# The second pass of the quantised feed-forward stage: from batch after batch to tiles of two batches in turn

## The chip, the cores and the metric

One core of one Trainium2 chip runs the whole kernel. The metric is the device time of one execution in microseconds; the kernel before takes 6087.02 us (median of 3 runs).

## The reference, cut to what matters

The program is a residual stack of four layers on x (8 batches of 512 tokens, 256 features), each with a cross attention and a feed-forward part. The change touches only the feed-forward part of the second layer, a quantised two-layer network with 1024 hidden features:

```python
def quant_act_uint8(x):
    s = max(max(x), EPS) / 255.0                 # one scale over the whole tensor
    return clip(round(x / s), 0, 255) * s, s

def quant_linear(x, w, b):                       # w: int8 per output channel, b: int32
    xq, s_in = quant_act_uint8(x)
    ...
    return einsum('btd,fd->btf', xq, wq) + bq

h = relu(quant_linear(x, w1, b1))                # 256 -> 1024
return quant_linear(h, w2, b2)                   # 1024 -> 256
```

The scale of h is a maximum over all batches and all hidden features, so no h can be rounded before all of it has been computed once. The kernel computes the hidden layer twice: a first pass for the maximum, a second pass that rounds and goes on to the output.

## The kernel before, in words

The kernel is a list of stages, each with its own semaphores and ended by a barrier over all engines (`C.end_stage()`). Inside a stage every engine has its own instruction list, written out by hand, and runs it in that order; semaphores alone tie the engines together. `quantised_stage` (L1082 to L1311) is the feed-forward part of the second layer, the fourth of the eight parts that follow each other with layer normalisations between them; its weights come with loads issued a stage earlier, so it issues no DMA of its own.

A hidden tile is (b, f): batch b of 8, chunk f of FK = 8 chunks of 128 hidden features, 512 tokens wide, kept in one of four PSUM buffers `ps_h[f % 4]`. An output tile is (b, t): token tile t of QT = 4 tiles of 128 tokens, 256 features wide, in one of two PSUM buffers `ps_o[t % 2]`.

First pass (L1181 and L1281): TensorE makes the 64 hidden tiles, VectorE reduces each to its maximum. Then VectorE makes the scales (L1186 to L1208).

Second pass, which the change rewrites, for each batch b:

- TensorE (L1294 to L1310): 8 hidden tiles of two matmuls each (L1277, 512 columns), then 4 output tiles of eight matmuls each (L1308, 256 columns), which need all 8 rounded tiles of the batch (`hq_ready`).
- ScalarE (L1246 to L1254): for each hidden tile one ReLU with scale and bias out of PSUM into one of two buffers `relu_h[f % 2]` (L1253). It may write a buffer when VectorE has rounded the tile two before (`hq_ready`).
- VectorE (L1209 to L1225): for each hidden tile one rounding into `hq[b % 2]` (L1215), then for each output tile three operations: times the scale row out of PSUM (L1219), plus the bias row (L1221), plus x (L1224), each followed by `dve.drain()`.

VectorE does all 8 roundings of a batch and then all 4 output tiles. TensorE and VectorE run the pass as a hardware loop over pairs of batches, ScalarE as one over batches.

Of the kernel before, what the change touches and what calls it, by code (L numbers as in the profile page):

```python
# [11 lines left out]
ALU = mybir.AluOpType  # L12
AX_X = mybir.AxisListType.X

P = 128
B, S, D = 8, 512, 256
QT = S // P
# [7 lines left out]
ROUND = 1.5 * 2.0 ** 23  # L25
# [1056 lines left out]
def quantised_stage(nc, C, early):  # L1082
# [3 lines left out]
    FK = F // P  # L1086
    with ExitStack() as ctx:
# [4 lines left out]
        w1T, w2T = sb("w1_int_T", [P, DK, F], BF16), sb("w2_int_T", [P, FK, D], BF16)  # L1092
# [15 lines left out]
        relu_h = sb("relu_h", [P, 2, S])  # L1108
# [30 lines left out]
        with nc.Block() as block:  # L1139
# [7 lines left out]
            @block.vector  # L1147
            def _(dve):
                dve.wait_ge(loaded, 64)
                nc.vector.tensor_copy(ident16[:], C.ident[:])  # L1150
                for wt, s, r, n in ((w1, s1, r1, FK), (w2, s2, r2, DK)):
                    nc.vector.tensor_reduce(s[:], wt[:], AX_X, ALU.max, apply_absolute_value=True)
                    dve.drain()
                    nc.vector.tensor_scalar(s[:], s[:], 1e-8, 1.0 / 127.0, ALU.max, ALU.mult)
                    dve.drain()
                    nc.vector.reciprocal(r[:], s[:])
                    dve.drain()
                for wt, wq, r, n in ((w1, w1q, r1, FK), (w2, w2q, r2, DK)):
                    for i in range(n):
                        nc.vector.tensor_scalar(wt[:, i, :], wt[:, i, :], r[:, i:i + 1], ROUND, ALU.mult, ALU.add)  # L1160
                    dve.drain()
                    nc.vector.tensor_scalar(wt[:], wt[:], -ROUND, 127.0, ALU.add, ALU.min)
                    dve.drain()
                    nc.vector.tensor_scalar(wq[:], wt[:], -128.0, None, ALU.max)
                dve.drain().then_inc(w_ready, 1)
                nc.vector.tensor_reduce(top[:], C.nT[:].rearrange("p c t -> p (c t)"), AX_X, ALU.max).then_inc(top_ready, 1)
                dve.wait_ge(top_reduced, 1)
                largest_to_scale(dve, 0)
                dve.sem_inc(n_scaled, 1)
                for c in range(DK):  # L1170
                    with dve.Fori(0, B // 2) as pair:
                        for u in range(2):
                            b = pair * 2 + u
                            dve.wait_ge(relu_ready, b + (c * B + 1))
                            nc.vector.tensor_scalar(nq[:, c, batch_cols(b)], relu_n[:, u, :], ROUND, -ROUND,
                                                    ALU.add, ALU.add).then_inc(n_ready, 1)
                nc.vector.tensor_scalar(f_scale[:], s1[:], s_in[:, 0:1], None, ALU.mult)
                dve.drain()
                bias(dve, b1, f_scale, f_inv, tmp1)

                with dve.Fori(0, B) as b:  # L1181
                    for f in range(FK):
                        dve.wait_ge(hid_ready, b * FK + f + 1)
                        nc.vector.tensor_reduce(most[:, f, bass.ds(b, 1)], ps_h[f % 4][:], AX_X, ALU.max).then_inc(hid_maxed, 1)
                dve.drain()
                nc.vector.tensor_reduce(tmp1[:], most[:], AX_X, ALU.max)  # L1186
                dve.drain()
                nc.vector.tensor_tensor(tmp1[:], tmp1[:], f_scale[:], ALU.mult)
                dve.drain()
                nc.vector.tensor_tensor(tmp1[:], tmp1[:], b1[:], ALU.add)  # L1190
                dve.drain()
                nc.vector.tensor_reduce(top[:], tmp1[:], AX_X, ALU.max)
                dve.drain()
                nc.vector.tensor_scalar(top[:], top[:], 0.0, None, ALU.max).then_inc(top_ready, 1)
                dve.wait_ge(top_reduced, 2)
                largest_to_scale(dve, 1)
                nc.vector.tensor_scalar(q_scale[:], f_scale[:], r_in[:, 1:2], None, ALU.mult)
                nc.vector.tensor_scalar(q_bias[:], b1[:], r_in[:, 1:2], None, ALU.mult)
                nc.vector.tensor_scalar(d_scale[:], s2[:], s_in[:, 1:2], None, ALU.mult)
                dve.drain().then_inc(scales_ready, 1)  # L1200
                bias(dve, b2, d_scale, d_inv, tmp2)
                for c in range(DK):
                    nc.vector.tensor_scalar(diag[:, 0, c, :], C.ident[:], d_scale[:, c:c + 1], None, ALU.mult)
                    nc.vector.tensor_scalar(diag[:, 1, c, :], C.ident[:], b2[:, c:c + 1], None, ALU.mult)
                dve.drain().then_inc(diag_ready, 1)
                dve.wait_ge(rows_ready, 1)
                nc.vector.tensor_copy(rows[:].rearrange("p a d -> p (a d)"), ps_r[0][:])
                dve.drain()  # L1208
                with dve.Fori(0, B // 2) as pair:  # L1209
                    for u in range(2):  # L1210
                        b = pair * 2 + u
                        for f in range(FK):
                            dve.wait_ge(relu2_ready, b * FK + f + 1)
                            dve.wait_ge(out_ready, pair * 2 * QT)
                            nc.vector.tensor_scalar(hq[u][:, f, :], relu_h[:, f % 2, :], ROUND, -ROUND,  # L1215
                                                    ALU.add, ALU.add).then_inc(hq_ready, 1)
                        for t in range(QT):
                            dve.wait_ge(out_ready, b * QT + t + 1)
                            nc.vector.tensor_tensor(out[:], ps_o[t % 2][:, :D], rows[:, 0, :], ALU.mult).then_inc(out_taken, 1)  # L1219
                            dve.drain()  # L1220
                            nc.vector.tensor_tensor(out[:], out[:], rows[:, 1, :], ALU.add)  # L1221
                            dve.drain()
                            x_tile = C.x[:, b * QT + t, :]
                            nc.vector.tensor_tensor(x_tile, x_tile, out[:], ALU.add)  # L1224
                            dve.drain()  # L1225

            @block.scalar
            def _(act):
# [14 lines left out]
                            nc.scalar.activation(relu_n[:, u, :], C.nT[:, c, batch_cols(b)], ACT.Relu,  # L1243
                                                 scale=r_in[:, 0:1]).then_inc(relu_ready, 1)
                act.wait_ge(scales_ready, 1)
                with act.Fori(0, B) as b:  # L1246
                    for f in range(FK):
                        act.wait_ge(hid2_ready, b * FK + f + 1)
                        if f >= 2:
                            act.wait_ge(hq_ready, b * FK + f - 1)  # L1250
                        else:
                            act.wait_ge(hq_ready, b * FK)
                        nc.scalar.activation(relu_h[:, f % 2, :], ps_h[f % 4][:], ACT.Relu, scale=q_scale[:, f:f + 1],  # L1253
                                             bias=q_bias[:, f:f + 1]).then_inc(relu2_ready, 1)  # L1254

            @block.tensor
            def _(pe):
# [17 lines left out]
                def hidden(b, f, ready):  # L1275
                    for c in range(DK):
                        ins = nc.tensor.matmul(ps_h[f % 4][:], w1T[:, c, f * P:(f + 1) * P], nq[:, c, batch_cols(b)],  # L1277
                                               start=(c == 0), stop=(c == DK - 1))
                    ins.then_inc(ready, 1)
# [11 lines left out]
                        ins = nc.tensor.matmul(ps_r[0][:, a * D + c * P:a * D + (c + 1) * P], C.ones[:], diag[:, a, c, :],  # L1291
                                               start=True, stop=True)
                ins.then_inc(rows_ready, 1)
                with pe.Fori(0, B // 2) as pair:  # L1294
                    for u in range(2):
                        b = pair * 2 + u
                        for f in range(FK):
                            if f >= 4:
                                pe.wait_ge(relu2_ready, b * FK + f - 3)
                            else:  # L1300
                                pe.wait_ge(relu2_ready, b * FK)
                                pe.wait_ge(hid_maxed, B * FK)
                            hidden(b, f, hid2_ready)
                        for t in range(QT):
                            pe.wait_ge(hq_ready, (b + 1) * FK)
                            pe.wait_ge(out_taken, b * QT + max(t - 1, 0))
                            for f in range(FK):
                                ins = nc.tensor.matmul(ps_o[t % 2][:, :D], hq[u][:, f, t * P:(t + 1) * P], w2T[:, f, :],  # L1308
                                                       start=(f == 0), stop=(f == FK - 1))
                            ins.then_inc(out_ready, 1)  # L1310
    C.end_stage()  # L1311


# [1853 lines left out]
```

## Time and profile before

| | us |
|---|---|
| median of 3 runs | 6087.02 (6086.43 to 6091.42) |
| the profiled execution's own time | 6064.5 |
| its span, first to last instruction | 6062.6 |
| first ReLU of the second pass starts | 2505.55 |
| last VectorE operation of the second pass starts | 2618.61 |

The profile is of one execution. Times in it count from its first instruction. Busy time is the time in which an engine had an instruction of the kernel in execution; PE is TensorE's matmuls, PEld its weight loads, DVE VectorE, ACT ScalarE, POOL GpSimd, SP the engine that issues DMAs. PEclk is TensorE's granted clock as a share of 2.4 GHz. In lists by time a row holds a run of alike instructions, its bracket the engine's idle time before it and what ended it ("issue": nothing that the profile shows).

### The profile page before, as it was taken

What the parts mean: (1) busy time and instruction counts of PE and PEld (TensorE: products, weight loads), DVE (VectorE), ACT (ScalarE), POOL (GpSimd) and SP (SyncE); (2) the same over time, 40 slices, a digit from 0 to 9 for tenths busy, and PEclk for the clock granted to TensorE, in tenths of its full rate; (3) what the DMA queues carried; (4) which work ended last, traced back from release to release, by engine and by line L of the source; (5) the groups of instructions that cost most, each with busy time, mean ns of one, the idle gap of its engine ahead of it and who ended that gap; (6) DMA issues with size and microseconds to landing.
All of it is one profiled execution on the core that took longest, in us unless ns stands there. A gap on an engine that the chain in (4) does not pass through costs nothing. (4 is left out here: it accounts for less than half of the span.)

```text
span 6062.6 us, 85854 instructions
## 1 busy us (share of the span) xinstructions
PE 4834.9 (80%) x26576; PEld 2452.7 (40%) x26588; DVE 3652.7 (60%) x7125; ACT 2149.3 (35%) x3809; POOL 1951.8 (32%) x1730
## 2 busy tenths in 40 slices
PE   6999999856949996579999999975799958888323
PEld 4555555524723333234444444433233324444212
DVE  4888888850047676656666666665567755555602
ACT  3222222212316565233333333331456534444000
POOL 2667666723232110014333443430211101110044
PEclk8999999878969999789999999988799979999666
DMA  3433333314622221000000000000222212221026
GB/s 105 123 92 98 91 92 91 91 45 152 200 75 70 67 63 35 0 28 1 1 0 0 0 0 0 0 6 2 65 67 65 63 48 59 63 63 39 1 102 134
DMA packets 267796, 348.11 MB, mean 57 GB/s; under 512 B 109288, under 2 KB 192362, under 8 KB 262444
## 3 DMA queue, kind: packets, MB, share of 16 engines
q1 hardware_dynamic: 226860, 250.92, 15.2%
q0 software_dynamic: 40704, 94.24, 5.8%
q8 instruction: 129, 2.11, 0.1%
q14 instruction: 103, 0.84, 0.0%
HBM read 252.99 MB, written 90.70 MB: 57 GB/s over the span
## 5 line engine op out<-in xcount | busy, mean ns | idle before, releaser
L2692 DVE TENSOR_REDUCE neg_max<-ps_scores 128x1 f32<-128x512 f32 (+3 forms) x1536 | 916.6, 622 | 561.8 <-PE ps_scores L2336 304.2
L2562 ACT ACTIVATE exps<-ps_scores_T 128x512 f32<-128x512 f32 (+3 forms) x1536 | 797.8, 543 | 854.0 <-PE ps_scores_T L2351 493.8
L1554 POOL DMA_INDIRECT gathered<-kv_table,row_index x768 | 798.5, 1040 | 419.1 <-issue 232.1
L2336 PE MATMUL ps_scores<-k_stack,q_stack 96*128 96x512 bf16 (+4 forms) x1536 | 566.9, 370 | 116.5 <-DVE neg_max L2692 89.1
L1749 PE MATMUL ps_picked<-ctx_T,kv_parts 128*64 128x512 bf16 x5376 | 617.1, 384 | 10.3 <-DVE ctx_T L1947 4.8
L731 DVE TENSOR_TENSOR exps<-ps_scores_T,max_spread 128x1024 f32<-128x1024 f32 x256 | 313.3, 1224 | 504.8 <-PE ps_scores_T L511 439.3
L2351 PE MATMUL ps_scores_T<-q_stack,k_stack 98*128 98x512 bf16 (+4 forms) x1536 | 551.7, 361 | 52.4 <-DMA q_stack<-max_parts 24.7
L1947 DVE TENSOR_SCALAR ctx_T<-index_all,key_numbers 128x1024 bf16<-128x1024 f16 x896 | 382.7, 491 | 119.4 <-PE ps_picked L1749 72.6
L651 ACT ACTIVATE exps<-exps 128x1024 f32<-128x1024 f32 x256 | 270.6, 1057 | 448.4 <-DVE exps L731 448.4
L1749 PEld LDWEIGHTS ps_picked<-ctx_T,kv_parts 128*64 128x64 bf16 x5376 | 293.9, 111 | 311.0 <-issue 51.2
L438 POOL TENSOR_TENSOR total<-total,exps 128x1024 f32<-128x1024 f32 x128 | 300.9, 2351 | 297.8 <-ACT exps L651 297.7
L2367 PE MATMUL ps_out<-exps,v 128*32 128x512 f32 (+3 forms) x3072 | 373.4, 558 | 1.7 <-ACT exps L2562 1.7
L2351 PEld LDWEIGHTS ps_scores_T<-q_stack,k_stack 98*128 98x128 bf16 (+1 forms) x1536 | 149.1, 98 | 505.5 <-ACT exps L2562 353.8
L2272 POOL TENSOR_TENSOR rest<-q_full,q_parts 128x512 f32<-128x512 f32 x48 | 55.4, 1154 | 857.6 <-ACTq L2543 578.6
L711 DVE TENSOR_REDUCE neg_max<-ps_scores 128x2 f32<-128x1024 f32 x256 | 311.1, 1215 | 19.1 <-PE ps_scores L490 19.1
L438 POOL TENSOR_TENSOR total<-exps 128x1024 f32<-128x1024 f32 x64 | 150.2, 2347 | 532.3 <-ACT exps L651 532.3
L511 PE MATMUL ps_scores_T<-q,k 64*128 64x512 f32 x1024 | 292.3, 638 | 0.6 <-DVE exps L731 0.6
L2336 PEld LDWEIGHTS ps_scores<-k_stack,q_stack 96*128 96x128 bf16 (+1 forms) x1536 | 151.7, 99 | 314.4 <-DVE neg_max L2692 208.4
L524 PE MATMUL ps_out<-exps,v 128*64 128x512 f32 x1024 | 276.9, 619 | 1.7 <-ACT exps L651 1.7
L490 PE MATMUL ps_scores<-k,q 64*128 64x512 f32 x1024 | 267.3, 592 | 4.0 <-DVE neg_max L711 3.3
L1610 ACT ACTIVATE picked<-ps_picked 128x512 f32<-128x512 f32 x224 | 133.1, 594 | 342.5 <-PE ps_picked L1749 251.6
L737 DVE RECIPROCAL recip<-recip 128x256 f32<-128x256 f32 x128 | 223.0, 1743 | 6.4 <-ACT recip L657 6.4
(451 smaller groups left out, 8043.8 us busy)
## 6 DMA issues: line engine op xcount, KB each, us to landing
index_all<-index_rows SPq DMA_DIRECT2D x224, 256.0 KB
q_parts_dram<-q_parts SPq DMA_DIRECT2D x144, 128.0 KB
k_parts_dram<-k_parts SPq DMA_DIRECT2D x144, 128.0 KB
q_stack<-q_parts_dram SPq DMA_DIRECT2D x96, 192.0 KB
k_stack<-k_parts_dram SPq DMA_DIRECT2D x96, 192.0 KB
kv_table<-kv_rows SPq DMA_DIRECT2D x128, 128.0 KB
gathered<-kv_table,row_index POOLq DMA_INDIRECT x768
q_stack<-q_parts_dram SPq DMA_DIRECT2D x96, 128.0 KB
```

Of the source, the lines that this page charges most:

```text
L438: nc.gpsimd.tensor_tensor(total[:], first[:], exps[i][:], ALU.add).then_inc(totalled, 1)
L511: ins = nc.tensor.matmul(ps_t[:, h * S:(h + 1) * S], k[u][own, i * P:(i + 1) * P], q[u][own, :], start=True, stop=True)
L711: nc.vector.tensor_reduce(neg_max[n[1] % 2][:, t * HG:(t + 1) * HG], ps_s[:].rearrange("p (h k) -> p h k", h=HG), AX_X, ALU.max, negate=Tr ...
L731: nc.vector.tensor_tensor(exps[i][:], ps_t[:].rearrange("p (h k) -> p h k", h=HG), max_spread[n[1] % 2][:], ALU.add).then_inc(shifted, 1)
L1554: nc.gpsimd.indirect_dma_start(got[x][:, t, n - pen[hp], h, :], None, table[u][hp // 2], bass.IndirectOffsetOnAxis(ap=row_idx[u][:, t, hp, ...
L1749: ins = nc.tensor.matmul(bank[h * CW:(h + 1) * CW, :], tab[:, c, 2 * hp + h, part, :], hot[:, n, c, h * S:(h + 1) * S], start=(c == 0 and ...
L1947: nc.vector.tensor_scalar(hot[:, n, c, :], idxb[n][:], of_chunk[:, c:c + 1], None, ALU.is_equal) \
L2336: ins = nc.tensor.matmul(ps_s[u % 2][:, :keys(t)], stack["q"][c][:MAX_ROW, hh, t * P:(t + 1) * P], stack["k"][c][:MAX_ROW, hh, :keys(t)], ...
L2351: ins = nc.tensor.matmul(ps_t[u % 2][:, q0:], stack["k"][c][:ROWS, hh, i * P:(i + 1) * P], stack["q"][c][:ROWS, hh, q0:], start=True, stop ...
L2367: ins = nc.tensor.matmul(ps_o[h * VW:(h + 1) * VW, q0:], v[c][:, i, (g % 2) * HQ + h, :], exps[i % 2][:, h, q0:], start=(i == 0), stop=(i ...
L2562: nc.scalar.activation(exps[i % 2][:, h, q0:], ps_t[u % 2][:, q0:], ACT.Exp).then_inc(exp_done, 1)
L2692: nc.vector.tensor_reduce(neg_max[ahead[1] % 2][:, u:u + 1], ps_s[u % 2][:, :keys(t)], AX_X, ALU.max, negate=True).then_inc(maxed, 1)
```

## The change

The three loops of the second pass are written out in Python, with no hardware loop left in it. All 8 hidden tiles of batch 0 come first. Then, for each batch b and output tile t, hidden tiles 2t and 2t + 1 of batch b + 1 stand ahead of output tile (b, t), on TensorE (hidden matmuls) and on VectorE (roundings). ScalarE's order stays. The waits count the same events with constants in place of registers; waits that are met from the start are left out. The buffers are those of before. VectorE's wait for `hq[b % 2]` to be free becomes: all outputs of batch b - 2 are made.

```diff
@@ vector @@
-                with dve.Fori(0, B // 2) as pair:
-                    for u in range(2):
-                        b = pair * 2 + u
-                        for f in range(FK):
-                            dve.wait_ge(relu2_ready, b * FK + f + 1)
-                            dve.wait_ge(out_ready, pair * 2 * QT)
-                            nc.vector.tensor_scalar(hq[u][:, f, :], relu_h[:, f % 2, :], ROUND, -ROUND,
-                                                    ALU.add, ALU.add).then_inc(hq_ready, 1)
-                        for t in range(QT):
...
+                def round_hidden(b, f):
+                    dve.wait_ge(relu2_ready, b * FK + f + 1)
+                    if b >= 2:
+                        dve.wait_ge(out_ready, (b - 1) * QT)
+                    nc.vector.tensor_scalar(hq[b % 2][:, f, :], relu_h[:, f % 2, :], ROUND, -ROUND,
+                                            ALU.add, ALU.add).then_inc(hq_ready, 1)
+                def add_output(b, t):
+                    dve.wait_ge(out_ready, b * QT + t + 1)
...
+                for f in range(FK):
+                    round_hidden(0, f)
+                for b in range(B):
+                    for t in range(QT):
+                        if b + 1 < B:
+                            round_hidden(b + 1, 2 * t)
+                            round_hidden(b + 1, 2 * t + 1)
+                        add_output(b, t)
@@ scalar @@
-                with act.Fori(0, B) as b:
+                for b in range(B):
                     for f in range(FK):
                         act.wait_ge(hid2_ready, b * FK + f + 1)
-                        if f >= 2:
+                        if b * FK + f >= 2:
                             act.wait_ge(hq_ready, b * FK + f - 1)
-                        else:
-                            act.wait_ge(hq_ready, b * FK)
@@ tensor @@
+                def hidden_again(b, f):
+                    if b * FK + f >= 4:
+                        pe.wait_ge(relu2_ready, b * FK + f - 3)
+                    hidden(b, f, hid2_ready)
+                def output(b, t):
+                    pe.wait_ge(hq_ready, (b + 1) * FK)
+                    if b * QT + t >= 2:
+                        pe.wait_ge(out_taken, b * QT + t - 1)
...
+                for f in range(FK):
+                    hidden_again(0, f)
+                for b in range(B):
+                    for t in range(QT):
+                        if b + 1 < B:
+                            hidden_again(b + 1, 2 * t)
+                            hidden_again(b + 1, 2 * t + 1)
+                        output(b, t)
```

The 64 hidden tiles, 64 ReLUs, 64 roundings and 32 output tiles are as many as before, with the same shapes.

## Rows read from the trace of the kernel before

**Rows 1.** The page: span, then busy time of the engines.
```profile
span 6062.6 us, 85854 instructions
PE 4834.9 (80%) x26576; PEld 2452.7 (40%) x26588; DVE 3652.7 (60%) x7125; ACT 2149.3 (35%) x3809; POOL 1951.8 (32%) x1730
```

**Rows 2.** Windows: length, then busy us (and count) of PE, PEld, DVE, ACT, POOL, PEclk, DMA share, GB/s; second pass, first pass.
```profile
2505.50:2619.20 113.70, 77.45 (x379) 43.31 (x380) 67.49 (x160) 44.50 (x64) 0.00 (x0) 0.76 0.00 0
2449.00:2498.00 49.00, 32.70 (x120) 12.45 (x128) 40.31 (x69) 0.00 (x0) 0.00 (x0) 0.91 0.00 0
```

**Rows 3.** Timeline, one batch: start, us, engine, line, output and inputs, count, idle before.
```profile
2535.71 0.43 DVE L1215 TENSOR_SCALAR hidden_int<-relu_h 128x512 bf16<-128x512 f32 x1 [0.57 <-ACT relu_h L1253]
2539.05 0.43 DVE L1215 TENSOR_SCALAR hidden_int<-relu_h 128x512 bf16<-128x512 f32 x1 [0.24 <-ACT relu_h L1253]
2539.62 5.34 PE L1308 MATMUL ps_out<-w_int_T,hidden_int 128*128 128x256 bf16 x32 [2.18 <-DVE hidden_int L1215]
2541.54 0.42 DVE L1219 TENSOR_TENSOR out<-ps_out,scale_and_bias_rows 128x256 f32<-128x256 f32 x1 [2.06 <-PE ps_out L1308]
2545.43 1.45 ACT L1253 ACTIVATE relu_h<-ps_hidden,q_bias,q_scale 128x512 f32<-128x512 f32 x2 [6.40 <-PE ps_hidden L1277]
```

**Rows 4.** Waits of the second pass: who waited for whom, us in total, times, longest.
```profile
PE ps_out L1308 <- DVE hidden_int L1215: 19.3, 8, 2.6
DVE out L1219 <- PE ps_out L1308: 17.6, 18, 2.1
DVE hidden_int L1215 <- ACT relu_h L1253: 15.1, 49, 1.1
```

**Rows 5.** Timeline of VectorE, end of one output part and the next roundings.
```profile
2602.94 0.42 DVE L1224 TENSOR_TENSOR x_res<-x_res,out 128x256 f32 x1 [0.17 <-issue]
2603.51 0.42 DVE L1219 TENSOR_TENSOR out<-ps_out,scale_and_bias_rows 128x256 f32<-128x256 f32 x1
2604.03 0.43 DVE L1221 TENSOR_TENSOR out<-out,scale_and_bias_rows 128x256 f32<-128x256 f32 x1
2604.62 0.42 DVE L1224 TENSOR_TENSOR x_res<-x_res,out 128x256 f32 x1 [0.17 <-issue]
2605.28 0.76 DVE L1215 TENSOR_SCALAR hidden_int<-relu_h 128x512 bf16<-128x512 f32 x2 [0.24 <-issue]
2605.80 4.12 ACT L1253 ACTIVATE relu_h<-ps_hidden,q_bias,q_scale 128x512 f32<-128x512 f32 x6 [1.48 <-DVE hidden_int L1215]
```

**Rows 6.** Timeline of the weight loads: outputs and hidden at full clock, hidden and outputs at half.
```profile
2557.09 1.41 PEld L1308 LDWEIGHTS ps_out<-w_int_T,hidden_int 128*128 128x128 bf16 x13
2558.51 1.93 PEld L1277 LDWEIGHTS ps_hidden<-n_int,w_int_T 128*128 128x128 bf16 x10
2449.87 0.15 PEld L1277 LDWEIGHTS ps_hidden<-n_int,w_int_T 128*128 128x128 bf16 x1 [0.28 <-issue]
2450.30 0.15 PEld L1277 LDWEIGHTS ps_hidden<-n_int,w_int_T 128*128 128x128 bf16 x1 [0.28 <-issue]
2569.93 2.07 PEld L1308 LDWEIGHTS ps_out<-w_int_T,hidden_int 128*128 128x128 bf16 x10
```

**Rows 7.** Windows of TensorE: idle, idle, busy, busy again; then two gaps of the first pass.
```profile
2509.10:2511.70 2.60, 0.00 (x1) 0.01 (x1) 1.71 (x4) 2.00 (x3) 0.00 (x0) 1.00 0.00 0
2522.50:2525.10 2.60, 0.01 (x1) 0.02 (x2) 1.71 (x4) 2.00 (x3) 0.00 (x0) 0.52 0.00 0
2525.10:2529.30 4.20, 4.20 (x20) 2.98 (x21) 1.70 (x5) 0.00 (x0) 0.00 (x0) 0.50 0.00 0
2529.30:2532.80 3.50, 3.50 (x24) 2.11 (x21) 2.69 (x7) 1.45 (x2) 0.00 (x0) 0.98 0.01 2
2461.00:2462.40 1.40, 0.00 (x0) 0.11 (x2) 1.13 (x2) 0.00 (x0) 0.00 (x0) 1.00 0.00 0
2466.20:2468.40 2.20, 0.00 (x0) 0.21 (x2) 1.69 (x3) 0.00 (x0) 0.00 (x0) 0.91 0.00 0
```

**Rows 8.** Timeline: start of the second pass, its end, first work of the next stage.
```profile
2505.55 5.55 ACT L1253 ACTIVATE relu_h<-ps_hidden,q_bias,q_scale 128x512 f32<-128x512 f32 x8 [57.56 <-PE ps_hidden L1277]
2511.14 0.43 DVE L1215 TENSOR_SCALAR hidden_int<-relu_h 128x512 bf16<-128x512 f32 x1 [0.24 <-ACT relu_h L1253]
2513.02 0.42 DVE L1219 TENSOR_TENSOR out<-ps_out,scale_and_bias_rows 128x256 f32<-128x256 f32 x1 [1.46 <-PE ps_out L1308]
2618.61 0.43 DVE L1224 TENSOR_TENSOR x_res<-x_res,out 128x256 f32 x1 [0.17 <-issue]
2620.08 2.71 DVE L182 BATCH_NORM_STATS2 stats<-x_res 128x6 f32<-128x256 f32 x8 [1.04 <-PEq L80]
```

**Rows 9.** Waits put down to issue: TensorE's longest of one line in the first 1300 us.
```profile
PEld ps_a L1697 <- issue: 44.3, 20, 5.8
```

More of the change, by code:

```diff
@@ L1208, in _ @@
                 dve.drain()
-                with dve.Fori(0, B // 2) as pair:
-                    for u in range(2):
-                        b = pair * 2 + u
-                        for f in range(FK):
-                            dve.wait_ge(relu2_ready, b * FK + f + 1)
-                            dve.wait_ge(out_ready, pair * 2 * QT)
-                            nc.vector.tensor_scalar(hq[u][:, f, :], relu_h[:, f % 2, :], ROUND, -ROUND,
-                                                    ALU.add, ALU.add).then_inc(hq_ready, 1)
-                        for t in range(QT):
[L1218 to L1225, printed above, removed]
+                def round_hidden(b, f):
[4 more added lines that the diff above has]
+                                            ALU.add, ALU.add).then_inc(hq_ready, 1)
@@ new lines, in add_output @@
+                def add_output(b, t):
+                    dve.wait_ge(out_ready, b * QT + t + 1)
+                    nc.vector.tensor_tensor(out[:], ps_o[t % 2][:, :D], rows[:, 0, :], ALU.mult).then_inc(out_taken, 1)
+                    dve.drain()
+                    nc.vector.tensor_tensor(out[:], out[:], rows[:, 1, :], ALU.add)
+                    dve.drain()
+                    x_tile = C.x[:, b * QT + t, :]
+                    nc.vector.tensor_tensor(x_tile, x_tile, out[:], ALU.add)
+                    dve.drain()
@@ L1293, in _ @@
                 ins.then_inc(rows_ready, 1)
[L1294 to L1310, printed above, removed]
+                pe.wait_ge(hid_maxed, B * FK)
+                def hidden_again(b, f):
[7 more added lines that the diff above has]
+                    for f in range(FK):
+                        ins = nc.tensor.matmul(ps_o[t % 2][:, :D], hq[b % 2][:, f, t * P:(t + 1) * P], w2T[:, f, :],
+                                               start=(f == 0), stop=(f == FK - 1))
+                    ins.then_inc(out_ready, 1)
+                for f in range(FK):
+                    hidden_again(0, f)
[5 more added lines that the diff above has]
+                        output(b, t)
     C.end_stage()
```

## The prediction

> **What bounds the kernel now.** I read the page first [rows 1]: TensorE is the busiest engine over the span, but a change inside one of many stages, each closed by a barrier, is worth what it does to that stage's own length. So I went to the second pass by windows [rows 2]. It lasts 113.7 us, and in it no engine is busy throughout: TensorE 77 us (at a granted clock of 0.76), VectorE 67 us, ScalarE 44.5 us. That is the mark of engines that take turns, and the timeline of one batch [rows 3] shows the turns. Roundings come every 0.67 us, at ScalarE's pace, until 2539.48. Only then can TensorE begin the outputs (2539.62), VectorE waits 2.06 us for the first of them (2541.54), and then has four output tiles to do while ScalarE stands still: it has filled its two buffers with the next batch's first two tiles (2545.43, 1.45 us) and must wait for a rounding, which is queued on VectorE behind the outputs. The waits [rows 4] say the same in sum: 19.3 us of TensorE for roundings, 17.6 us of VectorE for outputs, 15.1 us of VectorE for ReLUs. The reader is to see that the last two, 33 us of VectorE idle, are two different waits of the same engine, and that either one's cover would be the work behind the other. A batch takes about 14 us: 113.5 us from 2505.55 to 2619.04 [rows 8], over 8.
>
> **The change part by part.** No instruction that computes goes or comes; only the order, the waits and the loop instructions change. I cut the pass into 32 slots. A slot of the new order is two hidden tiles of the next batch and one output tile of this one; 28 slots are full, the last 4 have the output tile alone.
>
> *VectorE per full slot.* Start to start, from [rows 5]: L1219 to L1221 0.52 us (2603.51 to 2604.03), L1221 to L1224 0.59, L1224 to the first rounding 0.66, first to second rounding 0.33 (0.76 for two, of which the last is 0.43). From the second rounding to the next L1219 no row shows the pair; the nearest is the 0.33 between two roundings, which, as there, no drain separates, and the upper bound is the rounding's whole 0.43 us. The sum is 2.43 to 2.53 us with the loop's register work in it. Written out, the steps with register work in them may fall: the 0.59 to the 0.52 that stands where there is none, the 0.66 to 0.57, the step from L1224 to L1219 (2602.94 to 2603.51). That makes 2.27 us. I take 2.35 (an estimate between 2.27 and 2.53, nearer the lower end because no register work is left), and 1.6 us for a slot with the output alone (1.61 to 1.69 by the same steps: 0.52 + 0.52 or 0.59 + 0.57).
>
> *ScalarE per full slot.* Two ReLUs, 1.45 us [rows 3]. It may start 0.52 us after the first rounding starts (2605.28 to 2605.80, [rows 5]), so its second tile is ready 1.97 us after the slot began, and the next slot's second rounding is due at 2.35 + 0.33 = 2.68. It fits, with 0.7 us to spare.
>
> *TensorE per full slot.* Four hidden and eight output matmuls. At full clock the 13 output weight loads of [rows 6] take 1.42 us, 0.109 each, and the 10 hidden ones 1.93 us, some 0.2 each (I take 0.21); the slot is 4 x 0.21 + 8 x 0.109 = 1.71 us. At half clock a hidden matmul comes every 0.43 us and an output one every 0.213 ((2.07 - 0.15) / 9), and the slot is 3.42 us. So which engine sets the pace depends on the clock: at 2.4 GHz VectorE with 2.35, at 1.2 GHz TensorE with 3.42. I expect full clock. In [rows 7] one idle stretch of 2.6 us kept 1.00 and the next had 0.52, the 4.2 us of unbroken work behind it ran at 0.50, and the work after that at 0.98; in the first pass a gap of 1.4 us left the clock at 1.00, and one of 2.2 us had a fall in it. The new slot leaves gaps of 2.35 - 1.71 = 0.64 us.
>
> *Can TensorE be ahead?* By the waits in the diff, an output tile waits for L1219 of two tiles before, a hidden tile for the ReLU of four tiles before, so TensorE may run more than one slot ahead of VectorE. The one place where it cannot is the first output of a batch, which needs the batch's last rounding. That rounding stands ahead of VectorE's last output tile of the batch before, about 2.35 us ahead of the place where the new output is needed, and making it takes 8 x 0.109 plus about 0.4 us. Even at half clock (1.7 us and the same latency) it is just there. The two waits of [rows 4] on VectorE therefore go, and what is late next is VectorE itself.
>
> *Start and end.* Batch 0's hidden tiles run as now, ScalarE's pace, last rounding at 2511.14 [rows 8]. ScalarE goes on to the next batch's two tiles at the same 0.68 us pace, so their roundings end near 2512.9, before L1219 starts at 2513.02 in the old trace: the first output is not delayed. But TensorE idles some 1.6 us here and may be at half clock when it goes on, where its first full slot takes 3.4 us instead of 2.35. I charge 0.9 us once (an estimate: most of the difference; the upper end is the 1.07 us, the lower 0). From there 27 full slots to the last full one's L1219, four short ones, and 1.5 us to the end of the last L1224: 2513.0 + 0.9 + 27 x 2.35 + 4 x 1.6 + 1.5 = 2585.3. The old end is 2619.04, so 33.7 us go. Bounds: with 2.27 us a slot 35.9 go, with 2.53, and 1.69 for a short one, 28.4.
>
> *What else.* The branch at the end of a pair of batches goes with the sum above. The next stage starts its loads and its first VectorE operation 1.04 us after the pass ends, behind the barrier [rows 8]; nothing of it lies beside the pass, and there is no DMA in it (0.00 in [rows 2]) to collide with. All that is saved is saved from the span. Later stages' loops move to other places in the instruction stream, which I price at nothing, within 2 us either way. The profiled execution took 6064.5 us, 22.5 less than the median of the timed ones; I take the saving off the median: 6087.0 - 33.7 = 6053.3 us.
>
> **The rivals.**
>
> *The clock oscillates.* The new pass has TensorE stop briefly in every slot. If it gets the mean clock of the old one, 0.76 [rows 2], it is at half speed for 48% of the time and a slot is then 3.42 us, else 2.35: a mean of 1 / (0.48 / 3.42 + 0.52 / 2.35) = 2.77 us. That takes back 27 x 0.42 = 11.3 us: 22.4 saved, 6064.6 us. For it: the clock moved in every batch of the old pass. Against it: the first pass had 0.91 [rows 2], and its gaps are longer than the slot's. The Trainium skill speaks for this rival ("TensorE: Matmul & The Clock Gate", section "A second HAM failure mode: psum-queue depth-cycling"): a kernel that cycled PSUM buffers had brief idle times between matmul groups often enough for the clock to swing between its two levels. By that rule the slot would be the 2.77 us above; this trace so far is against it, with 1.00 across the 1.4 us gap of the first pass.
>
> *Half clock throughout.* A slot is 3.42 us: 27 x 1.07 = 28.9 come back, 4.8 saved, 6082 us. Against it: TensorE would then never stop, and in [rows 7] such unbroken work was followed by full clock.
>
> *TensorE cannot run ahead.* If the two-deep buffers make it start a slot's hidden tiles only when VectorE has taken the last output, a slot is a chain: L1219 0.52, hidden tiles 0.85, two ReLUs 1.45, rounding 0.43, about 3.25 us. 27 x 0.9 = 24.3 come back: 9.4 saved, 6078 us. Against it are the counts of the waits; for it, that each hand-over costs some tenths that I left out.
>
> *The written-out code starves an engine (slower).* The loops become some 900 instructions on TensorE (12 matmuls, 12 weight loads and 4 waits in each of 32 slots), some 400 on VectorE and 200 on ScalarE. If the supply of straight code stalls one of these engines once a batch for the longest idle time put down to issue on a line of TensorE, 5.8 us [rows 9], that is 8 x 5.8 = 46.4 us: 6087.0 - 33.7 + 46.4 = 6099.7. It decides from 33.7 / 8 = 4.2 us a batch. Against it: the 5.8 us is the largest of 20 that average 2.2, and that line stands where VectorE is waited for.
>
> **How the numbers follow.** The forecast has 0.75, the oscillating clock 0.11, half clock 0.03, no run ahead 0.06, starved code 0.05. The time is the forecast's, 6053. Its own range, from the slot's bounds, is 6051 to 6059; the timed runs before spread over 5 us. The range that I give, 6042 to 6070, has room below for a cheaper slot than I can see in the rows and for another level of the measurement, and above takes in the oscillating clock; it leaves out the last three cases and a little of the rest, under 2 in 10. About 0.2% (12 us) is what a measurement of this kernel can tell from no change. Faster by more: the forecast and the oscillation, 0.86, and none of the others. Within it: half clock and no run ahead, 0.09. Slower: 0.05.
>
> **What would show it.** In the profile after, the second pass should last some 80 us instead of 113.5, VectorE should be busy over 80% of it, and its busy time should be as before (67 us or a little less). Roundings should stand in pairs 2.35 us apart with no wait for ReLUs, and VectorE's waits for outputs should be only at the start. TensorE's clock should be 0.9 or more, with gaps of about 0.6 us, and L1308's waits for roundings should shrink from 19.3 to a few us. ScalarE should run in pairs of 1.45 us. The prediction is wrong if slots are near 2.8 us with a clock near 0.76 (first rival), near 3.4 us with TensorE never idle (second), if VectorE idles in every slot at full clock (third), or if one engine stops for several us on issue once or more a batch (fourth). It would also be wrong if the pass shortened as said and the kernel's time did not.

## The result, and the profile after

The changed kernel takes 6054.97 us (median of 5 runs, 6037.21 to 6057.56), the kernel before 6087.02 us (median of 5, 6085.06 to 6094.23). The ratio is 0.9944, with a 95% interval of 0.9928 to 0.996: 24 to 44 us faster. The prediction was 6053 us.

The profiled execution took 6057.56 us with a span of 6055.6, only 7.0 us under the span of before. So the spans of two single executions are no measure of this change, and the first reading is where the pass begins and ends. Here is the timeline of the kernel after, at the last full slot and at the end of the pass (columns as in [rows 5]; L1260 is now the ReLU, L1214 the rounding, L1313 the output matmul, L1284 the hidden one, and the last row is the first operation of the next stage):

```profile
2588.28 0.76 DVE L1214 TENSOR_SCALAR hidden_int<-relu_h 128x512 bf16<-128x512 f32 x2
2588.96 0.42 DVE L1219 TENSOR_TENSOR out<-ps_out,scale_and_bias_rows 128x256 f32<-128x256 f32 x1
2589.47 0.42 DVE L1221 TENSOR_TENSOR out<-out,scale_and_bias_rows 128x256 f32<-128x256 f32 x1
2589.97 0.42 DVE L1224 TENSOR_TENSOR x_res<-x_res,out 128x256 f32<-128x256 f32 x1
2590.53 0.76 DVE L1214 TENSOR_SCALAR hidden_int<-relu_h 128x512 bf16<-128x512 f32 x2
...
2593.28 0.42 DVE L1219 TENSOR_TENSOR out<-ps_out,scale_and_bias_rows 128x256 f32<-128x256 f32 x1 [0.63 <-PE ps_out L1313]
...
2598.85 0.43 DVE L1224 TENSOR_TENSOR x_res<-x_res,out 128x256 f32<-128x256 f32 x1
2600.16 2.71 DVE L182 BATCH_NORM_STATS2 stats<-x_res 128x6 f32<-128x256 f32 x8 [0.89 <-PEq L80]
```

The first ReLU starts at 2522.56 in this execution, so the pass lasts 2599.28 - 2522.56 = 76.7 us; before it was 113.5 [rows 8]. The 36.8 us are the gain. The start lies 17.0 us later than in the profile of before, which comes from the stages ahead of it (the norm ahead of this stage begins at 2397.81 us against 2380.58). So the pass ends 19.8 us earlier than before; 12.8 us of that are gone by the end of the span, in stages whose code is the same, and 7.0 are left. Two single executions cannot say whether such a difference belongs to the change or to the spread. The windows of the pass, as in [rows 2], and its waits, as in [rows 4]:

```profile
2522.60:2599.20 76.60, 58.41 (x376) 36.89 (x380) 63.00 (x160) 45.95 (x64) 0.00 (x0) 0.98 0.00 1
```
```profile
PE ps_out L1313 <- DVE hidden_int L1214: 14.7, 8, 2.8
ACT relu_h L1260 <- DVE hidden_int L1214: 14.2, 17, 1.2
DVE hidden_int L1214 <- ACT relu_h L1260: 3.5, 10, 1.0
DVE out L1219 <- PE ps_out L1313: 0.6, 1, 0.6
```

VectorE's wait for outputs went from 17.6 to 0.6 us and its wait for ReLUs from 15.1 to 3.5, which is the start, where batch 0 still comes at ScalarE's pace. TensorE still waits 14.7 us for roundings, now before the first output of each batch; that is idle time of an engine that is ahead. Its clock is 0.98 against 0.76, and its busy time fell from 77.5 to 58.4 us with the same matmuls. One batch of it, in the timeline: TensorE works through some four slots without a stop, from 2528.83 to 2535.96 (weight loads of L1313 at 2530.36, 2532.10 and 2533.84, 1.74 us apart), then waits for the batch's last rounding and is again in time.

```profile
2532.10 0.97 PEld L1313 LDWEIGHTS ps_out<-w_int_T,hidden_int 128*128 128x128 bf16 x8
2533.84 0.97 PEld L1313 LDWEIGHTS ps_out<-w_int_T,hidden_int 128*128 128x128 bf16 x8
2535.91 0.76 DVE L1214 TENSOR_SCALAR hidden_int<-relu_h 128x512 bf16<-128x512 f32 x2
2536.43 1.45 ACT L1260 ACTIVATE relu_h<-ps_hidden,q_bias,q_scale 128x512 f32<-128x512 f32 x2 [0.74 <-DVE hidden_int L1214]
2536.73 1.05 PE L1313 MATMUL ps_out<-w_int_T,hidden_int 128*128 128x256 bf16 x8 [0.78 <-DVE hidden_int L1214]
```

### The profile page after: what moved, and what is told of

Read it like the earlier page. It is cut to its first block and busy times, and to the rows that moved or that the text cites. A ratio compares the mean times of both kernels' runs of the same rounds, so it can differ in the third digit from the quotient of the medians.

```text
span 6055.6 us, 85514 instructions
## 1 busy us (share of the span) xinstructions
PE 4831.2 (80%) x26574; PEld 2453.2 (41%) x26588; DVE 3647.5 (60%) x7125; ACT 2151.8 (36%) x3809; POOL 1956.5 (32%) x1730
## 3 DMA queue, kind: packets, MB, share of 16 engines
q1 hardware_dynamic: 226860, 250.92, 15.8%
```

## The experiments

The theory: the gain is overlap. VectorE no longer waits in the full slots and sets a slot of 2.26 us; TensorE (1.74 us at full clock) and ScalarE (1.45 us) are hidden behind it because they run ahead. Eleven variants were run, and the changed kernel a second time. In the table the pass is from the first ReLU's start to the end of the last addition to x, from each kernel's profile; the ratio is to the kernel before, timed with it on the same chip (medians of before from 6074 to 6091 us).

| kernel | pass, us | ratio (95% interval) |
|---|---|---|
| before | 113.5 | 1 |
| changed | 76.7 | 0.9944 (0.9928 to 0.996) |
| changed, again | 76.7 | 0.9939 (0.9921 to 0.9957) |
| old order, written out | 107.7 | 1.0 (0.9986 to 1.0013) |
| new order, in loops | 81.3 | 0.9953 (0.9935 to 0.9971) |
| no lead of TensorE | 94.7 | 0.9975 (0.9961 to 0.9988) |
| no bias addition | 60.9 | one run |
| two output tiles at once | 79.2 | 0.9948 (0.9932 to 0.9964) |
| bias on GpSimd | 76.8 | 0.9937 (0.9914 to 0.996) |
| both of these | 82.4 | 0.9959 (0.9942 to 0.9975) |
| two tiles, four ReLU buffers | 64.6 | 0.9913 (0.9899 to 0.9926) |
| bias on TensorE | 63.1 | 0.9915 (0.9902 to 0.9929) |
| four ReLU buffers alone | 76.6 | one run |
| two tiles, four buffers, bias on TensorE | 63.3 | 0.9919 (0.9903 to 0.9934) |

**Order or writing out?** The change does two things at once. The first experiment keeps only the writing out:

```diff
-                for f in range(FK):
-                    hidden_again(0, f)
                 for b in range(B):
+                    for f in range(FK):
+                        hidden_again(b, f)
                     for t in range(QT):
-                        if b + 1 < B:
-                            hidden_again(b + 1, 2 * t)
-                            hidden_again(b + 1, 2 * t + 1)
                         output(b, t)
```
(and the same on VectorE)

> The second pass written out with constant waits as in the changed kernel, but in the old order: 8 hidden tiles of a batch, then its 4 output tiles. Theory (the gain is overlap: VectorE no longer waits for ReLUs in one half of a batch and for TensorE in the other): most of the gain is gone. Writing out alone takes the register work from VectorE's steps (1.69 to 1.51 us for an output tile, 0.5 us at every second batch), some 1 us a batch: the pass lasts about 105 us (113.5 before, 76.6 changed), the kernel about 6079. Rival (the gain is the loop and register work that went): the pass lasts about 77 us and the kernel is near 6055.

The pass lasts 107.7 us: of the 36.8 us, 5.8 come with the writing out alone, a little less than the 8.5 expected. The reason for the little less is in its timeline: VectorE's chain got shorter (L1221 to L1224 0.50 us in place of 0.59), but then it waited for TensorE. The expectation took 1.51 us from one output tile of a batch to the next; 13 of the 24 such steps took 1.64 to 1.71 us instead, some 2.4 us in all. In the batch shown and in a later one at 2566.3 TensorE's clock was 0.50 or 0.51 over these steps, and its mean over the pass was 0.78 (the window below the timeline).

```profile
2539.22 0.42 DVE L1219 TENSOR_TENSOR out<-ps_out,scale_and_bias_rows 128x256 f32<-128x256 f32 x1 [1.14 <-PE ps_out L1310]
2539.74 0.42 DVE L1221 TENSOR_TENSOR out<-out,scale_and_bias_rows 128x256 f32<-128x256 f32 x1
2540.24 0.42 DVE L1224 TENSOR_TENSOR x_res<-x_res,out 128x256 f32<-128x256 f32 x1
2540.86 0.42 DVE L1219 TENSOR_TENSOR out<-ps_out,scale_and_bias_rows 128x256 f32<-128x256 f32 x1 [0.19 <-PE ps_out L1310]
```
```profile
2505.90:2613.60 107.70, 76.74 (x375) 43.78 (x380) 67.45 (x160) 44.79 (x64) 0.00 (x0) 0.78 0.00 1
```

The time of the whole kernel does not show the 5.8 us (0.1%): the interval of its ratio is 0.27% wide.

The second keeps the order and takes back most of the writing out: batches 1 to 6 (24 of the 28 full slots) stand in a hardware loop over pairs, with addresses and waits from registers; batches 0 and 7 stay written out.

```diff
-                for b in range(B):
-                    for t in range(QT):
...
+                with dve.Fori(0, B // 2 - 1) as pair:
+                    slots(pair * 2 + 1, 1)
+                    slots(pair * 2 + 2, 0)
```

> The new order, but batches 1 to 6 in a hardware loop over pairs with register waits and addresses (batch 0 and 7 written out), ScalarE's batches 1 to 7 in a loop. Theory (overlap): nearly all of the gain stays. A slot of VectorE gets its register work back, 2.26 to 2.43 us in 24 of 28 slots, and three branches of 0.5 us: the pass lasts 81 to 83 us, the kernel about 6060. Rival (writing out): the pass is above 100 us.

The pass lasts 81.3 us, as expected. VectorE's steps have their register work back: the slot is 2.41 to 2.43 us, and the branch costs 0.5 us more each time, once in eight slots:

```profile
2540.13 0.43 DVE L1224 TENSOR_TENSOR x_res<-x_res,out 128x256 f32 x1 [0.17 <-issue]
2541.28 0.76 DVE L1232 TENSOR_SCALAR hidden_int<-relu_h 128x512 bf16<-128x512 f32 x2 [0.73 <-issue]
...
2543.06 0.42 DVE L1224 TENSOR_TENSOR x_res<-x_res,out 128x256 f32 x1 [0.17 <-issue]
2543.71 0.76 DVE L1232 TENSOR_SCALAR hidden_int<-relu_h 128x512 bf16<-128x512 f32 x2 [0.22 <-issue]
...
2546.12 0.76 DVE L1232 TENSOR_SCALAR hidden_int<-relu_h 128x512 bf16<-128x512 f32 x2 [0.21 <-PE ps_out L1342]
```

So 32.2 us of the 36.8 are the order, and 4.6 us are what writing out these 24 slots is worth in the new order.

**Does TensorE's lead matter?** The third experiment adds one wait on TensorE ahead of each pair of hidden tiles:

```diff
+                        if b * QT + t:
+                            pe.wait_ge(out_taken, b * QT + t)
                         if b + 1 < B:
                             hidden_again(b + 1, 2 * t)
```

> The changed kernel, but TensorE waits until VectorE has taken the last output tile before it makes the next two hidden tiles. Theory (TensorE's lead hides its time and ScalarE's from VectorE; without it a slot is a chain): taken 0.52 us after the output tile's first operation starts, first hidden tile 0.6, two ReLUs 1.45, rounding and hand-over 0.8, so a slot of about 3.3 us in place of 2.26, a pass of about 104 us and a kernel near 6082: as slow as the old order. Rival (the lead is not needed, VectorE's own 2.26 us covers the chain): slot 2.3, pass 77 us.

The pass lasts 94.7 us. The slot is 2.94 us, longer than 2.26 as the theory said, but shorter than the 3.3 expected: the chain's links are 0.47 us to the first hidden matmul, 0.64 to the first ReLU, 0.81 and 0.67 to the two roundings, and 0.34 from the second rounding to the next L1219, where 0.8 was expected; that operation follows the start of the rounding, not its end. In its timeline VectorE waits for ReLUs in every slot:

```profile
2559.70 0.41 DVE L1219 TENSOR_TENSOR out<-ps_out,scale_and_bias_rows 128x256 f32<-128x256 f32 x1
2560.17 1.04 PE L1284 MATMUL ps_hidden<-n_int,w_int_T 128*128 128x512 bf16 x3 [1.03 <-DVE out L1219]
2560.81 1.45 ACT L1260 ACTIVATE relu_h<-ps_hidden,q_bias,q_scale 128x512 f32<-128x512 f32 x2 [1.49 <-PE ps_hidden L1284]
2561.62 0.43 DVE L1214 TENSOR_SCALAR hidden_int<-relu_h 128x512 bf16<-128x512 f32 x1 [0.49 <-ACT relu_h L1260]
2562.29 0.43 DVE L1214 TENSOR_SCALAR hidden_int<-relu_h 128x512 bf16<-128x512 f32 x1 [0.24 <-ACT relu_h L1260]
2562.63 0.41 DVE L1219 TENSOR_TENSOR out<-ps_out,scale_and_bias_rows 128x256 f32<-128x256 f32 x1
```

TensorE's mean clock was 0.99, so the clock has no part in it. The third rival's mechanism was thus real and its price 18 us, half of the gain; the waits as they stand in the change keep it away.

**Is the pass the same from run to run?**

> The changed kernel once more beside the three others, as their measure. Theory (VectorE is the bound, from one execution): the pass lasts 76.6 us again within 1 us, whatever the rest of the kernel does, and the kernel is 32 to 37 us faster than before. Rival (the clock swings in some executions): the pass is several us longer in this one.

It is: 2511.2 to 2587.9 us, 76.7 again, while the kernel's span was 6044.8 against 6055.6. The 10.8 us between these two executions lie outside the pass. The clock, however, did swing here, with a mean of 0.94 and a fall in the middle of the pass, twice; these are the rows of the two stops of TensorE, the window behind the first (columns as in [rows 2]) and the one pair of roundings that it delayed:

```profile
2543.98 1.68 PE L1313 MATMUL ps_out<-w_int_T,hidden_int 128*128 128x256 bf16 x8 [2.19 <-DVE hidden_int L1214]
2571.34 1.72 PE L1313 MATMUL ps_out<-w_int_T,hidden_int 128*128 128x256 bf16 x8 [1.99 <-DVE hidden_int L1214]
2545.20:2547.20 2.00, 2.00 (x8) 0.80 (x6) 1.69 (x6) 0.65 (x1) 0.00 (x0) 0.50 0.00 0
2547.67 0.96 DVE L1214 TENSOR_SCALAR hidden_int<-relu_h 128x512 bf16<-128x512 f32 x2
```

The eight output matmuls behind each stop took 1.68 and 1.72 us where they take 1.05 at full clock, and the four hidden ones behind them 1.92 and 1.91 us for 1.03. VectorE lost 0.20 us to the first fall and 0.25 to the second (its slots there were 2.46 and 2.51 us). So the rival's clock came, in this execution, and its several us did not. The output that TensorE began at 2543.98 was taken at 2546.09: it is far enough ahead to be slow for about a slot. What a longer stretch at half clock would cost in this order no run shows.

**Does VectorE set the slot?** Without the addition of the bias row (L1221 and its drain taken out):

> The changed kernel without the addition of the bias row on VectorE (the output lacks the bias). Theory (VectorE sets the slot at 2.26 us, TensorE needs 1.74): the slot falls by nearly the whole 0.50 us of that step, to 1.76, and TensorE becomes nearly as busy as VectorE; the pass lasts about 61 us. Rival (ScalarE's or TensorE's hand-overs set the slot): it stays near 2.2 us and the pass above 74 us.

The pass lasts 60.9 us, as expected: the full 0.5 us of every output tile comes back, 15.8 us over 32 tiles. TensorE is then busy 57 us of 61:

```profile
2513.60:2574.50 60.90, 57.25 (x382) 36.37 (x380) 49.83 (x128) 46.18 (x64) 0.00 (x0) 0.99 0.01 1
```

That is work left out, so the next question was how much of it can be had with the bias kept.

**Two output tiles at once.** Each PSUM buffer `ps_o` takes two tiles side by side, and VectorE's three operations run over 512 columns:

```diff
-                    nc.vector.tensor_tensor(out[:], ps_o[t % 2][:, :D], rows[:, 0, :], ALU.mult).then_inc(out_taken, 1)
+                    nc.vector.tensor_tensor(out[:], both, rows[:, 0:1, :].broadcast_to([P, 2, D]), ALU.mult) \
+                        .then_inc(out_taken, 1)
```

> The changed kernel with VectorE's three output operations over two output tiles at once (512 columns in one PSUM bank). Theory (VectorE is the bound, and part of each operation is a fixed cost): an operation of 512 columns takes 0.69 + 0.08 us against two of 0.42 + 0.08, so two slots take 3 x 0.78 + 4 x 0.34 = 3.7 us in place of 4.52, the slot is 1.85, and the pass lasts about 64 us. Rival (coarser hand-over eats it: TensorE and ScalarE stand still for a pair): the pass stays at 70 us or more.

The expectation missed: 79.2 us, slower than the change. The operations have the expected 0.69 us and VectorE's busy time fell to 58 us, but its waits for ReLUs came back, 15.5 us of them. The timeline names the cause: four roundings now stand in a row, and ScalarE, with two buffers, cannot start the third ReLU before the first rounding is done.

```profile
2563.61 0.76 DVE L1214 TENSOR_SCALAR hidden_int<-relu_h 128x512 bf16<-128x512 f32 x2
2564.14 2.79 ACT L1263 ACTIVATE relu_h<-ps_hidden,q_bias,q_scale 128x512 f32<-128x512 f32 x4 [1.94 <-DVE hidden_int L1214]
2564.94 0.43 DVE L1214 TENSOR_SCALAR hidden_int<-relu_h 128x512 bf16<-128x512 f32 x1 [0.57 <-ACT relu_h L1263]
2565.61 0.43 DVE L1214 TENSOR_SCALAR hidden_int<-relu_h 128x512 bf16<-128x512 f32 x1 [0.24 <-ACT relu_h L1263]
2565.96 0.68 DVE L1220 TENSOR_TENSOR out<-ps_out,scale_and_bias_rows 128x512 f32<-128x512 f32 x1
```

If that is the cause, two more buffers cure it:

```diff
-        relu_h = sb("relu_h", [P, 2, S])
+        relu_h = sb("relu_h", [P, 4, S])
...
-                        if b * FK + f >= 2:
-                            act.wait_ge(hq_ready, b * FK + f - 1)
+                        if b * FK + f >= 4:
+                            act.wait_ge(hq_ready, b * FK + f - 3)
```

> Two output tiles at once on VectorE, as in the run that lasted 79 us, but with four ReLU buffers in place of two. Theory (there VectorE had four roundings in a row, and with two buffers the third waited for a ReLU that could only start after the first rounding): the wait for ReLUs goes, two slots take 4 x 0.34 + 3 x 0.78 = 3.7 us, the pass lasts 64 to 66 us, the kernel is about 11 us faster than the changed one. Rival (coarse hand-over between TensorE and VectorE is what cost): the pass stays above 74 us.

The pass lasts 64.6 us, and two slots take 3.73 us:

```profile
2550.39 1.43 DVE L1214 TENSOR_SCALAR hidden_int<-relu_h 128x512 bf16<-128x512 f32 x4
2551.74 0.69 DVE L1220 TENSOR_TENSOR out<-ps_out,scale_and_bias_rows 128x512 f32<-128x512 f32 x1
2552.51 0.69 DVE L1223 TENSOR_TENSOR out<-out,scale_and_bias_rows 128x512 f32<-128x512 f32 x1
2553.28 0.69 DVE L1226 TENSOR_TENSOR x_res<-x_res,out 128x512 f32<-128x512 f32 x1
2554.12 1.43 DVE L1214 TENSOR_SCALAR hidden_int<-relu_h 128x512 bf16<-128x512 f32 x4
```

The control, the change with four ReLU buffers and nothing else:

> The changed kernel with four ReLU buffers and nothing else. Theory (VectorE is the bound and never waits for a ReLU after the start): nothing changes, the pass lasts 76 to 77 us. Rival (the ReLU buffers already cost the changed kernel something): 74 us or less.

76.6 us. The buffers are worth 14.6 us beside the two-tile operations and nothing without them.

**The bias on GpSimd**, which has nothing to do in the pass:

```diff
+                pool.wait_ge(rows_copied, 1)
+                for b in range(B):
+                    x_batch = C.x[:, b * QT:(b + 1) * QT, :]
+                    nc.gpsimd.tensor_tensor(x_batch, x_batch, rows[:, 1:2, :].broadcast_to([P, QT, D]), ALU.add) \
+                        .then_inc(x_biased, 1)
```

> The changed kernel with the bias row added to x by GpSimd, one operation a batch of 128x1024 (2.4 us each for such a shape elsewhere), beside the pass. Theory: as without the bias addition, slot 1.76, pass about 61 us. Rival (GpSimd's accesses slow VectorE while they run, or VectorE's first output waits for GpSimd): VectorE's operations get longer than 0.42 us, and the pass lasts 65 us or more.

The pass lasts 76.8 us, nothing gained, and the rival was right, more strongly than written. While GpSimd's eight operations ran, from 2518.95 to 2538.65, VectorE's roundings came one per GpSimd operation: each ended some 0.3 us after one of them, the longest after 2.56 us instead of 0.43. ScalarE's ReLUs kept their 0.78 us in that time:

```profile
2518.95 19.70 POOL L1150 TENSOR_TENSOR x_res<-x_res,scale_and_bias_rows 128x1024 f32<-128x1024 f32 x8 [6.67 <-DVE scale_and_bias_rows L1213]
2519.14 20.12 DVE L1220 TENSOR_SCALAR hidden_int<-relu_h 128x512 bf16<-128x512 f32 x9 [1.04 <-ACT relu_h L1266]
...
2540.91 0.42 DVE L1225 TENSOR_TENSOR out<-ps_out,scale_and_bias_rows 128x256 f32<-128x256 f32 x1 [0.65 <-PE ps_out L1319]
```

The first output came 22.6 us after the first ReLU in place of 7.5; behind that VectorE's operations had their short times again. What was saved behind it, 54.2 us from there to the end of the pass in place of 69.3, just paid for the 15.1 us of delay; that the two are equal is chance. With both edits:

> Both: two output tiles at once and the bias on GpSimd. Theory: VectorE's slot is (2 x 0.78 + 4 x 0.34) / 2 = 1.46 us, TensorE's 1.74, so TensorE is the bound: slot 1.75, pass about 60 us, no better than with the bias on GpSimd alone but for the short slots. Rival (neither is the bound): the slot falls to 1.5.

82.4 us: nearly the same delay (the first output is 16.0 us later than with two tiles alone), and the ReLU wait of the two-tile form beside it (14.9 us).

**The bias on TensorE.** The bias is a whole number of steps of the output scale, so it can be added to the integers in PSUM: its upper bits and the rest, each as bf16, on 64 partitions each, times a constant 1/64.

```diff
-                    dve.drain()
-                    nc.vector.tensor_tensor(out[:], out[:], rows[:, 1, :], ALU.add)
...
+                    ins = nc.tensor.matmul(ps_o[t % 2][:, :D], share64[:], bias16[:], start=False, stop=True)
```

> The changed kernel with the bias, as whole numbers in two bf16 parts, added by TensorE: one more matmul of 256 columns in each output tile, one operation less on VectorE. Theory: VectorE's slot is 1.76 us, TensorE's 1.74 + 0.11 = 1.85, so TensorE sets the slot at 1.85 and the pass lasts 63 to 65 us, the kernel some 12 us faster than the changed one. Rival (TensorE cannot hold full clock and full load at once, or its hand-overs add to a slot that it now bounds): slot 2.0 or more, pass above 68 us.

The pass lasts 63.1 us, the slot is 1.84 us (L1227 at 2549.80, 2551.65, 2553.49), and the kernel is at 0.9915 where the change was at 0.9944 and 0.9939. The step of 0.0023 that 13.7 us would make fits; the change's second interval overlaps this one's by 0.0008, so it is the pass that shows the gain and the times that agree with it. This form and the two-tile form with four buffers (64.6 us) are the fastest so far that leave no work out. All three together:

> Two output tiles at once, four ReLU buffers and the bias on TensorE. Theory (at 1.85 us TensorE is the bound in the kernel with the bias on TensorE): VectorE's share falls to 1.46 us a slot and brings nothing in the full slots; the pass lasts 61 to 64 us and TensorE is busy without a gap. Rival: VectorE's hand-overs still counted, and the pass falls below 60 us.

63.3 us. VectorE now waits (0.53 us for a ReLU) and TensorE's slot is 1.85 us, by its bias matmul at 2540.42 and 2542.27: it is the bound, and nothing that VectorE is spared helps.

```profile
2540.42 0.10 PEld L1324 LDWEIGHTS ps_out<-bias,share 128*128 128x128 bf16 x1
2541.40 1.11 DVE L1222 TENSOR_SCALAR hidden_int<-relu_h 128x512 bf16<-128x512 f32 x3 [0.53 <-ACT relu_h L1269]
2542.27 0.10 PEld L1324 LDWEIGHTS ps_out<-bias,share 128*128 128x128 bf16 x1
```

## Why the prediction was right, point by point

- **VectorE is the bound and its slot.** Right, with 2.26 us for the 2.35 taken, right at the lower bound of 2.27. The steps are 0.68 for two roundings, 0.51, 0.50 and 0.57; the one that no row of before showed, rounding to L1219, is 0.35. I had put a share of register work into the estimate that written-out code has not. From the first L1219 to that of the last full slot, 27 slots, it was 61.2 us for the forecast's 63.45: 2.3 us.
- **The start.** L1219 first ran 7.5 us after the first ReLU, as before. The 0.9 us charged for half clock did not come: the clock was 1.00 from there on, so the gap of the start did not make it fall in this execution.
- **The end.** In this execution the charge would have belonged here. With nothing left to prepare, TensorE idled from 2588.6 on, and its next outputs ran at half clock, which cost VectorE its one wait of 0.63 us. In the second execution the last stop for a rounding was 1.34 us, the clock stayed at 1.00 to the end of TensorE's work, and VectorE had no such wait. The windows of the kernel after (columns as in [rows 2]):

```profile
2586.60:2588.60 2.00, 1.98 (x15) 1.15 (x12) 1.69 (x5) 1.39 (x2) 0.00 (x0) 1.00 0.00 0
2588.60:2590.60 2.00, 0.00 (x0) 0.00 (x0) 1.69 (x6) 1.45 (x2) 0.00 (x0) 1.00 0.00 0
2590.60:2592.60 2.00, 1.25 (x6) 0.89 (x7) 1.83 (x5) 0.00 (x0) 0.00 (x0) 0.59 0.00 0
2592.60:2594.60 2.00, 2.00 (x13) 1.47 (x11) 1.20 (x4) 0.00 (x0) 0.00 (x0) 0.56 0.00 0
```

- **The sum.** 33.7 us were forecast for the pass and 36.8 came: 2.3 from the slots, 0.9 from the start, 0.4 from the short slots (1.51 us for 1.6), less the 0.6 at the end. The timed medians moved by 32 us; the ratios, 0.9944 and 0.9939, stand for 34 and 37 us and hold 36.8 in their intervals. The nearness of 6053 to 6055 is therefore partly luck: the pass was forecast 3.1 us too dear, and the medians of whole kernels are no finer than that.
- **The clock.** The time that the first rival gave did not come; its clock came in part. The means were 0.98 and 0.94. In the first execution stops of 0.8 to 2.2 us, once a batch, left the clock at 1.00, and only the last, 2.77 us, did not; in the second it fell after two of them, 2.19 and 1.99 us long. By the Trainium skill ("TensorE: Matmul & The Clock Gate", section "A second HAM failure mode: psum-queue depth-cycling") short stops between matmul groups can make it swing; the second trace agrees, with 0.50 behind the 2.19 us stop, and the first does not. My reason for full clock, gaps of only 0.64 us, was wrong: the real stops are as long as the 2.2 us gap of [rows 7] that had a fall in it. That the clock held in the first execution is luck as far as these runs tell. That a fall cost VectorE only 0.20 to 0.25 us is not: it fits TensorE's lead, which the forecast had right and the rival's sum, which made every slot at half clock 3.42 us long, had not.
- **TensorE's gaps.** Here I was wrong in form: I expected 0.6 us in every slot. TensorE runs ahead through about four slots' work and stops once a batch, for the last rounding. I also expected L1308's waits for roundings to shrink to a few us; they are 14.7 us in the first execution and 11.7 in the second. That changed little in the time (0.63 us in the first, 0.45 in the second), but it took the ground from my reading of the clock.
- **VectorE's share.** It was busy for 63.0 us of 76.6, 82%, as expected.
- **No starved engine.** VectorE had 0.9 us of issue in three places in the pass, so the slower rival did not come.

## What to carry to other kernels

When no engine is busy throughout a stage, add up each engine's work in one round of the loop, in the same unit; here the largest sum gave the round's length where the others could run ahead, to a few per cent: 2.35 us for a measured 2.26, 3.7 for 3.73 (two slots), 1.85 for 1.84. Check in the waits by how many rounds each may lead: here one extra wait took half of the gain, and a coarser VectorE operation lost more than it saved until ScalarE had the buffers for it. And measure a change of half a per cent in its own stage: the same kernel's span moved by 11 us between two executions with the pass at 76.7 us in both.

## What the runs showed of the hardware

- While GpSimd added 128x1024 f32, 2.34 to 2.52 us each, VectorE's roundings (128x512, f32 to bf16, both in SBUF) were held up almost completely: each ended some 0.3 us after a GpSimd operation, up to 2.56 us for one of 0.43. Work moved to an idle GpSimd was not free.
- The drained steps between written-out VectorE operations on 256 columns are 0.50 us for 0.42 of work, on 512 columns 0.77 for 0.69. With register addresses the step of 0.50 is 0.59, and in the run with the new order in loops the step over the loop's end was 0.5 us longer (1.15 for 0.65).
- TensorE held a mean granted clock of 0.99 with 57.25 us of work in a pass of 60.9 (no bias addition).
- With the same kernel, stops of TensorE of up to 2.20 us left its clock at 1.00 in one execution, and in another two stops of 2.19 and 1.99 us were followed by half clock, 0.50 over the window from 2545.20 to 2547.20.
